# Two attention layers: the pass for the softmax maxima in pairs of 64-row matmuls on the halves of TensorE's array

## The chip, the cores and the metric

One Trainium2 chip, one of its cores. The metric is the device time of one execution in microseconds, taken as the median of several runs.

## What is computed

Two layers over 2048 tokens of width 128, in float32. Layer 0 is a Mamba block (projections, a causal convolution, a selective scan over 16 states, gates) followed by causal attention and a mixture of experts. Layer 1 is causal attention again and a second mixture of experts. Both attentions have 16 heads of width 8:

```python
scores = einsum('bhqd,bhkd->bhqk', q, k)          # causal, T = 2048
attn = softmax(where(causal, scores, neg), axis=-1)
ctx = einsum('bhqk,bhkd->bhqd', attn, v)
```

## The kernel before, in words

The five engines have a program each, which go through the stages in one order (lines 2042 to 2092): Mamba, attention 0, experts 0, attention 1, experts 1. The change touches the two attentions and a table of constants.

**Parts.** q and k are split into three bf16 parts each (`split`, L1382), whose products of part by part add up to the float32 product. A head has 8 channels, so 9 products of parts make 72 rows of contraction (`ROWS`, L28). SP stores the parts to DRAM (L937, L939) and loads them per head with the rows repeated: `eq`, `ek` for the scores and `mq`, `mk` for the maxima, each doubly buffered (`load`, L943; 6 DMAs for a buffer). `eq` has three more rows, the negative row maxima, against ones in `ek`: 75 rows.

**Maximum pass.** For each head the kernel first finds the largest score of every query. Query tiles of 128 lie on the output's partitions, up to 512 keys along a PSUM bank. The causal half has 34 banks' worth of products (`MAX_PIECES`, L630): 24 of whole 512-column products, and 10 of diagonal ones, 6 of which hold two products side by side. PE writes a piece to one of four banks of psum_b, the ring (`ring`, L901; `ring_piece`, L1121; L1126), and DVE reads it to one maximum per query (`max_read`, L1396: L1406 whole, L1403 with the causal mask). After the last piece of a head DVE splits the maxima (L1459 to L1463), PE turns them (L1130), and SP takes them through DRAM into `eq` (`maxrow`, L950).

**Scores and context.** The second computation has keys on the partitions: 36 score pieces a head (`SCORES`, L599; L1138, with the mask added by L1141) go to three banks of psum_a; ACT takes the exponential (L1315); PE multiplies by the values (`context`, L1144; L1157, f32, 10 sets a head, four 32-column groups of the array side by side), with a column of ones for the sum. ACT reads finished chunks (L1306). Once per pair of heads PE sums the four groups (L1167) and turns the result (L1174), and DVE divides (L1476, L1479).

**Order.** `step_order` (L639) writes out what PE does in a head: 36 slots, each with one score piece (three ahead of its exponential), maxima as they fall due by DVE's estimated time (`vector_time`), then the sum or turn, then a context set if its last exponential belongs to this slot. The maxima of a step are pieces 17 to 33 of the next head and 0 to 16 of the one after. All engines follow the same list: PE waits before each ring piece until the bank's last content is read (`ring_wait`, L1118), DVE until it is filled. Heads run in pairs, the six middle pairs in a hardware loop (L1213). Before the loop a first ring (`FIRST_RING`, L695) and early pieces (`early_piece`, L1041) make the first head's maxima; their rows come from a matmul of 8-row parts with `spread_rows` (L1038), a table that POOL writes at the start (L257 to L263), read out by ACT (L1262, L1268).

Of the kernel before, what the change touches and what calls it, by code (L numbers as in the profile page):

```python
# [12 lines left out]
P = 128  # L13
# [3 lines left out]
CW = 512  # L17
# [10 lines left out]
ROWS = 9 * HD  # L28
E0, F0, CAP = 16, 512, 2 * (T // 16)
# [8 lines left out]
def program(nc, a, out):  # L38

    with ExitStack() as ctx:  # L40
# [33 lines left out]
        spread_rows = sb("spread_rows", [HD, 2, 3, 9 * HD], BF16)  # L74
# [152 lines left out]
        def constants_pool(e):  # L227
# [31 lines left out]
            blocks = spread_rows[:, :, :, :].rearrange("p w i (r j d) -> p w i r j d", r=3, d=HD)  # L259
# [379 lines left out]
        def step_order(first=False, turns=False, maxima=True, early=True, scores=True):  # L639
# [7 lines left out]
            order = []  # L647
# [5 lines left out]
            total = sum(vector_time(x) for x in queue)  # L653
            done = 0
            for t in range(NSC):
# [13 lines left out]
            return order + queue  # L669

        def ring_of(order):
            return [x for x in order if x[0] in ("max", "maxrow", "sum", "turn")]
# [258 lines left out]

        def att_sync(e, s):
            for c in range(NC):
                cols = slice(c * CW, (c + 1) * CW)
                e.wait_ge(s.qk_split, c + 1)
                for i in range(3):
                    e.dma_start(s.q_dram[:, i, :, cols], s.parts[:, 0, i, cols]).then_inc(s.parts_stored, 16)  # L937
                for i in range(5):
                    e.dma_start(s.k_dram[:, i, :, cols], s.parts[:, 1, i % 3, cols]).then_inc(s.parts_stored, 16)  # L939
# [3 lines left out]
            def load(q, k, h, b, done):  # L943
                for r in range(3):
                    e.dma_start(q[24 * r:24 * r + 24, b, :],
                                s.q_dram[bass.ds(h, 1), :, :, :].rearrange("a i d t -> (a i d) t")).then_inc(done, 16)
                    e.dma_start(k[24 * r:24 * r + 24, b, :],
                                s.k_dram[bass.ds(h, 1), r:r + 3, :, :].rearrange("a i d t -> (a i d) t")).then_inc(done, 16)
# [7 lines left out]
            def step(h, b, load_max=True):  # L956

                e.wait_ge(s.context_done, NS_H * (h + 1))
                load(s.eq, s.ek, h + 1, 1 - b, s.e_loaded[1 - b])
                maxrow(h + 1, 1 - b)  # L960
                if load_max:
                    load(s.mq, s.mk, h + 3, 1 - b, s.m_loaded[1 - b])

            load(s.mq, s.mk, 1, 1, s.m_loaded[1])
            e.wait_ge(rows_made, 2 * NC * (s.L + 1))
            load(s.eq, s.ek, 0, 0, s.e_loaded[0])
            maxrow(0, 0)
            load(s.mq, s.mk, 2, 0, s.m_loaded[0])
# [3 lines left out]
            for h in range(NH - 4, NH - 1):  # L972
                step(h, h % 2, load_max=h + 3 < NH)
# [52 lines left out]
        def att_pe(e, s):  # L1026
# [14 lines left out]
            def early_piece(x):  # L1041
# [6 lines left out]
                if kind == "rows":  # L1048
                    spread(early_bank(at)[0:ROWS, :], k, c).then_inc(early_filled, 1)
                else:  # L1050
                    e.wait_ge(rows_made, s.L * 2 * NC + 2 * (c + 1))
                    for i, c, width, place in MAX_PIECES[k][0]:
                        m = e.matmul(early_bank(at)[:, place:place + width], s.mq[0:ROWS, 0, i * P:(i + 1) * P],
                                     s.mk[0:ROWS, 0, c * CW:c * CW + width], start=True, stop=True)
                    m.then_inc(early_filled, 1)

            for what, c in s.order:
# [15 lines left out]
                elif what in ("rq", "rk"):  # L1073
                    w = ("rq", "rk").index(what)
                    e.wait_ge(s.qkv_read, NC)
                    i = spread(psum_b[0:ROWS, w * CW:(w + 1) * CW], w, c)
# [1047 lines left out]
```

## Time and profile before

| what | us |
|---|---|
| runs: median of 3 | 1723.74 (1720.43 to 1726.5) |
| profiled execution, span | 1721.0 |
| mean granted TensorE clock over it | 0.917 of full |
| one middle pair of heads (of 6 a layer) | 53.46 |
| PE / DVE / ACT busy in such a pair | 53.46 / 47.1 / 41.2 |

The profiled execution is given by its span from the first to the last instruction; that is 2.7 us below the median of the runs and lies within their range. Engines are PE (matmul), PEld (weight load), DVE, ACT, POOL and SP. A line such as L1126 is a line of the kernel before.

### The profile page before, as it was taken

The numbers are of one execution on the slowest core, as the hardware profiler recorded it, in microseconds if no ns is written. First come the engines' busy times: TensorE is split into PE (matmuls) and PEld (weight loads), VectorE is DVE, ScalarE is ACT, GpSimd is POOL, SyncE is SP. The second block draws the span as 40 slices with busy tenths as digits, with TensorE's granted clock in tenths as the row PEclk, the third lists the DMA queues.
The fourth block names the chain that finished last, engine by engine and source line by source line (L and its number), as shares of the span: only waits on it lengthen the run. The fifth ranks groups of instructions, "written<-read, shape, count | busy, mean of one in ns | idle before, by whom it ended". The sixth has DMA issues, their size and how long they took to land.

```text
span 1721.0 us, 29297 instructions
## 1 busy us (share of the span) xinstructions
PE 1485.9 (86%) x8521; PEld 686.7 (40%) x8522; DVE 1259.4 (73%) x2865; ACT 939.4 (55%) x1851; POOL 440.4 (26%) x304
## 2 busy tenths in 40 slices
PE   6757566789999999999639568999999999889998
PEld 3222122332334443443338432434434433356665
DVE  7699999678888888885282258888888888044444
ACT  3743323253777777777613251877777777641221
POOL 6479979321101011010135450000110101100000
PEclk9888999976999999999859865999999999979999
DMA  3112212041211112110073243111121111000001
GB/s 79 40 49 84 75 62 87 0 121 34 57 44 42 46 38 56 42 42 15 32 218 63 52 100 82 37 50 43 42 56 42 42 42 29 1 19 19 19 18 34
DMA packets 64436, 88.42 MB, mean 51 GB/s; under 512 B 13656, under 2 KB 47648, under 8 KB 64224
## 3 DMA queue, kind: packets, MB, share of 16 engines
q1 hardware_dynamic: 62320, 83.37, 17.1%
q0 software_dynamic: 2048, 4.20, 1.8%
q8 instruction: 35, 0.57, 0.1%
q14 instruction: 33, 0.27, 0.1%
HBM read 74.36 MB, written 13.17 MB: 51 GB/s over the span
## 4 chain that ended last, share of the span: by engine, by line
PE 70%; DVE 19%; ACT 6%; POOL 2%; issue 2%; DMA 1%; DVEq 0%; SPq 0%; POOLq 0%; ACTq 0%
PE psum_a L1157 17%; PE psum_a L1138 16%; PE psum_b L1126 13%; DVE arena L589 6%; DVE arena L556 4%; PE psum_a L1920 4%; PE psum_b L1920 4%; PE psum_b L1929 2%; ACT psum_a L480 2%; POOL arena L1672 2%; PE psum_a L1929 2%; PE psum_a L1141 2%; DVE extra L1406 2%; PE psum_a L309 2%; ACT arena L1315 1%
## 5 line engine op out<-in xcount | busy, mean ns | idle before, releaser
L1315 ACT ACTIVATE arena<-psum_a 128x512 f32<-128x512 f32 (+3 forms) x1280 | 594.2, 538 | 139.0 <-PE psum_a L1138 72.8
L1406 DVE TENSOR_REDUCE extra<-psum_b 128x1 f32<-128x512 f32 x768 | 487.5, 683 | 56.3 <-PE psum_b L1126 51.3
L1138 PE MATMUL psum_a<-arena 75*128 75x512 bf16 (+3 forms) x1280 | 418.0, 354 | 3.3 <-ACT arena L1315 2.1
L1126 PE MATMUL psum_b<-arena 72*128 72x512 bf16 (+2 forms) x1234 | 400.4, 362 | 3.3 <-DVE extra L1406 2.3
L1157 PE MATMUL psum_a<-arena,extra 128*32 128x512 f32 (+5 forms) x2944 | 313.4, 509 | 1.8 <-ACT arena L1315 1.4
L1403 DVE CUSTOM_DVE_ANT_0 extra<-psum_b,mask_q 128x128 bf16<-128x128 f32 (+3 forms) x512 | 225.0, 486 | 44.6 <-PE psum_b L1126 28.8
L1138 PEld LDWEIGHTS psum_a<-arena 75*128 75x128 bf16 x1280 | 119.3, 98 | 281.5 <-ACT arena L1315 206.6
L1002 POOL TENSOR_TENSOR arena<-arena 128x512 f32<-128x512 f32 x64 | 81.4, 1272 | 400.3 <-ACT arena L1306 269.5
L294 POOL TENSOR_TENSOR arena<-arena,extra 128x1024 f32<-128x1024 f32 x48 | 170.7, 3570 | 41.4 <-DVE arena L589 29.2
L1126 PEld LDWEIGHTS psum_b<-arena 72*128 72x128 bf16 x1234 | 114.5, 99 | 105.0 <-DVE extra L1406 13.9
L1157 PEld LDWEIGHTS psum_a<-arena,extra 128*32 128x32 f32 x2944 | 82.3, 108 | 120.1 <-ACT arena L1315 52.2
L1306 ACT ACTIVATE arena<-psum_a 128x512 f32<-128x512 f32 x128 | 76.4, 597 | 94.6 <-PE psum_a L1157 94.6
L987 POOL COPY extra<-arena 128x128 f32 (+1 forms) x32 | 9.5, 301 | 414.3 <-PE psum_a L1157 414.3
L394 PE MATMUL psum_b<-arena,ident 128*128 128x512 f32 x192 | 100.6, 662 | 16.3 <-DVE arena L566 10.9
L1141 PE MATMUL psum_a<-mask_k,ident_bf 128*128 128x128 bf16 x512 | 100.7, 223 | 0.0
L480 ACT ACTIVATE psum_a<-arena,a_neg 128x1024 f32<-128x1024 f32 x32 | 35.8, 1118 | 108.6 <-DVE arena L589 108.6
L384 PE MATMUL psum_a<-arena,select 96*128 96x512 bf16 x64 | 20.3, 399 | 69.8 <-DVE arena L556 68.8
L556 DVE TENSOR_TENSOR arena<-arena,psum_a 128x2048 f32<-128x2048 f32 x32 | 72.4, 2262 | 1.8 <-PE psum_a L384 1.8
L1920 PE MATMUL psum_a<-arena 128*128 128x512 f32 x144 | 67.2, 611 | 0.0
L394 PEld LDWEIGHTS psum_b<-arena,ident 128*128 128x128 f32 x192 | 39.8, 212 | 63.0 <-issue 45.0
L1920 PE MATMUL psum_b<-arena 128*128 128x512 f32 x144 | 64.8, 593 | 0.0
L1141 PEld LDWEIGHTS psum_a<-mask_k,ident_bf 128*128 128x128 bf16 x512 | 51.0, 100 | 31.9 <-issue 1.6
(321 smaller groups left out, 1734.2 us busy)
## 6 DMA issues: line engine op xcount, KB each, us to landing
arena<-q_parts SPq DMA_DIRECT2D x186, 96.0 KB
arena<-k_parts SPq DMA_DIRECT2D x186, 96.0 KB
extra<-c_rows SPq DMA_DIRECT2D x32, 512.0 KB, 3.6
arena<-in_L_ffn_fc_w_dram SPq DMA_DIRECT2D x32, 256.0 KB, 5.4
k_parts<-arena SPq DMA_DIRECT2D x40, 128.0 KB, 2.4
q_parts<-arena SPq DMA_DIRECT2D x24, 128.0 KB, 2.4
arena<-in_L_ffn_w_dram SPq DMA_DIRECT2D x24, 128.0 KB, 2.2
expert_outputs<-arena SPq DMA_DIRECT2D x16, 128.0 KB, 1.8
```

The lines of the kernel that those rows point to most:

```text
L294: e.tensor_tensor(hc[step % 2][m], hs[step % 2][:, m, :], c_rows[step % NCB], ALU.mult).then_inc((hc0_done, hc1_done)[m], 1)
L394: i = e.matmul(psum_b[:, m * HALF + c * CW:m * HALF + (c + 1) * CW], ident[:, :], hc[step % 2][m][:, c * CW:(c + 1) * CW], start=(step % N ...
L556: e.tensor_tensor(dBu[step % 2], du[:, :, h * HALF:(h + 1) * HALF], psum_a[:, 0:HALF].unsqueeze(1).to_broadcast([P, NM, HALF]), ALU.mult). ...
L589: e.tensor_tensor_scan(hs[step % 2][:, m, :], (dA0, dA1[step % 2])[m], dBu[step % 2][:, m, :], start, ALU.mult, ALU.add).then_inc(scan_don ...
L1126: m = e.matmul(ps[:, at:at + width], s.mq[0:ROWS, b, i * P:(i + 1) * P], s.mk[0:ROWS, b, c * CW:c * CW + width], start=True, stop=True)
L1138: m = e.matmul(score_bank(p)[:, at:at + width], s.ek[0:ROWS + 3, b, j * P:(j + 1) * P], s.eq[0:ROWS + 3, b, (c + 1) * CW - width:(c + 1) * ...
L1141: m = e.matmul(score_bank(p)[:, at:at + P], ident_bf[:, :], mask_k[:, :], start=False, stop=True)
L1157: m = e.matmul(context_bank[32 * g:32 * g + 32, left:right], s.vs[:, b, j, :], probabilities(s, b, kind, quad, k, CW)[:, left:right], star ...
L1315: m = e.activation(probabilities(s, b, kind, quad, k, width), score_bank(p)[:, at:at + width], ACT.Exp)
L1403: m = e.tensor_tensor_reduce(unread[:, at:at + length], ps[:, at:at + length], mask_q[:, 2 * CW - length:], 1.0, NEG, ALU.add, ALU.max, s. ...
L1406: m = e.tensor_reduce(s.mpart[:, i, c:c + 1], ps[:, at:at + length], AX.X, ALU.max)
L1920: i = e.matmul(ps[:, (KH * m + k) * CW:(KH * m + k + 1) * CW], w[:, b, k * P:(k + 1) * P], xfT[:, c * CW:(c + 1) * CW], start=True, stop=True)
```

## The change

The maxima use 8 of the 9 products of parts (the smallest, last part by last part, is left out), which makes 64 rows, stored twice: rows 0 to 63 and 64 to 127. The first parts are stored in DRAM in another order for it, and a head's load of `mq` and `mk` becomes 12 DMAs. `step_order` puts maxima in groups of two ("burst"), which may span the end of a head, and places them after the contexts of a slot. PE waits once for both banks, writes the first piece from the first copy and the second from the second copy. The ring keeps its four banks. The first ring and the early pieces use the first copy, one piece at a time. `spread_rows` becomes 128 columns wide, written in 32 small copies, and ACT reads 128 rows of it instead of 72. Scores, exponentials, contexts and DVE's reads stay as they were.

```diff
+COPIES, TILE_ROWS = 2, 8 * HD
+MAX_ROWS = COPIES * TILE_ROWS
+MAX_PARTS = ((2, 0, 1, 2, 0, 1, 0, 1), (0, 1, 2, 1, 2, 0, 0, 1))
...
             for w in range(2):
-                for i in range(3):
-                    e.tensor_copy(blocks[:, 0, i, i, :, :] if w == 0 else blocks[:, 1, i, :, i, :],
-                                  ident_bf[0:HD, 0:HD].unsqueeze(1).to_broadcast([HD, 3, HD])).then_inc(consts_ready, 1)
-        SPREADS = 19
+                for r in range(COPIES):
+                    for j, i in enumerate(MAX_PARTS[w]):
+                        e.tensor_copy(spread_rows[:, w, i, r * TILE_ROWS + j * HD:r * TILE_ROWS + (j + 1) * HD],
+                                      ident_bf[0:HD, 0:HD]).then_inc(consts_ready, 1)
+        SPREADS = 13 + 16 * COPIES
...
-            total = sum(vector_time(x) for x in queue)
-            done = 0
+            groups = []
+            for x in queue:
+                if x[0] == "max" and groups and groups[-1][0][0] == "max" and len(groups[-1]) < COPIES:
+                    groups[-1].append(x)
+                else:
+                    groups.append([x])
+
+            def group_time(group):
+                return sum(vector_time(x) for x in group)
+            total = sum(group_time(group) for group in groups)
+            slots = NSC if early else 3 * NSC // 5
+            order, done = [], 0
             for t in range(NSC):
                 p = t + LOOK
                 if p < NSC or scores:
                     order.append(("scores", p % NSC, p // NSC))
-                while queue and done < total * (t + 1) / (NSC if early else 3 * NSC // 5):
-                    done += vector_time(queue[0])
-                    order.append(queue.pop(0))
                 if turns and t == SUM_SLOT:
                     order.append(("sum", 0, 0))
                 if turns and t == TURN_SLOT:
...
                     if SET_SLOT[n] == t:
                         order.append(("context", n, 0))
-            return order + queue
+                due = total * (t + 1) / slots
+                while groups and done < due:
+                    group = groups.pop(0)
+                    done += group_time(group)
+                    order += [group[0]] if group[0][0] != "max" else [("burst", [(n, ahead) for _, n, ahead in group], 0)]
+            assert not groups
+            return order
...
+        Q_ORDER = (2, 0, 1)
+        MAX_LOADS = 6 * COPIES * 16
...
+            def load_max(h, b):
+                for r in range(COPIES):
+                    for j in range(3):
+                        rows = slice(TILE_ROWS * r + 3 * HD * j, min(TILE_ROWS * r + 3 * HD * (j + 1), TILE_ROWS * (r + 1)))
+                        e.dma_start(s.mq[rows, b, :],
+                                    s.q_dram[bass.ds(h, 1), j // 2:3, :, :].rearrange("a i d t -> (a i d) t")).then_inc(s.m_loaded[b], 16)
+                        e.dma_start(s.mk[rows, b, :],
+                                    s.k_dram[bass.ds(h, 1), j + j // 2:j + 3, :, :].rearrange("a i d t -> (a i d) t")).then_inc(s.m_loaded[b], 16)
...
-            def ring_piece(h, b, n, x):
-
-                ps, kind, k = ring(n), x[0], x[1]
-                if kind == "max":
-                    for i, c, width, at in MAX_PIECES[k][0]:
-                        m = e.matmul(ps[:, at:at + width], s.mq[0:ROWS, b, i * P:(i + 1) * P], s.mk[0:ROWS, b, c * CW:c * CW + width],
-                                     start=True, stop=True)
-                else:
-                    e.wait_ge(s.maxrow_split, h + 1)
-                    m = e.transpose(ps[:, 0:64].bitcast(BF16), s.mparts[:, :], ident_bf[:, :])
+            def max_piece_of(b, n, k, copy):
+
+                rows = slice(TILE_ROWS * copy, TILE_ROWS * (copy + 1))
+                for i, c, width, at in MAX_PIECES[k][0]:
+                    m = e.matmul(ring(n)[:, at:at + width], s.mq[rows, b, i * P:(i + 1) * P], s.mk[rows, b, c * CW:c * CW + width],
+                                 start=True, stop=True)
                 m.then_inc(s.ring_filled, 1)
...
+                    elif what == "burst":
+                        if (0, 2) in k:
+                            e.wait_ge(s.m_loaded[b], MAX_LOADS * (pair + 1 + b))
+                        ring_wait(first_piece(kind, pair, b) + idx + len(k) - 1)
+                        for copy, (n, after) in enumerate(k):
+                            max_piece_of((b + after) % 2, phase(kind, b) + idx + copy, n, copy)
+                        idx += len(k)
```

## Rows read from the trace of the kernel before

**Rows 1.** The profile's page: busy, slices, costliest groups

```profile
PE 1485.9 (86%) x8521; PEld 686.7 (40%) x8522; DVE 1259.4 (73%) x2865; ACT 939.4 (55%) x1851; POOL 440.4 (26%) x304
...
PE   6757566789999999999639568999999999889998
...
DVE  7699999678888888885282258888888888044444
...
L1406 DVE TENSOR_REDUCE extra<-psum_b 128x1 f32<-128x512 f32 x768 | 487.5, 683 | 56.3 <-PE psum_b L1126 51.3
...
L1126 PE MATMUL psum_b<-arena 72*128 72x512 bf16 (+2 forms) x1234 | 400.4, 362 | 3.3 <-DVE extra L1406 2.3
...
L1403 DVE CUSTOM_DVE_ANT_0 extra<-psum_b,mask_q 128x128 bf16<-128x128 f32 (+3 forms) x512 | 225.0, 486 | 44.6 <-PE psum_b L1126 28.8
```

**Rows 2.** Windows, L1476 to L1476: us, PE, PEld, DVE, ACT, POOL busy, clock, DMA, GB/s

```profile
478.78:532.24 53.46, 53.46 (x392) 21.38 (x390) 47.11 (x130) 41.20 (x89) 5.63 (x6) 1.00 0.18 46
...
692.63:746.10 53.47, 53.47 (x392) 21.40 (x390) 47.11 (x130) 41.21 (x89) 5.63 (x6) 1.00 0.17 45
```

**Rows 3.** Timeline of PE: start, us, what

```profile
542.00 0.38 PE L1138 MATMUL psum_a<-arena 75*128 75x512 bf16 x1
...
542.65 0.38 PE L1126 MATMUL psum_b<-arena 72*128 72x512 bf16 x1
542.96 1.07 PE L1157 MATMUL psum_a<-arena,extra 128*32 128x512 f32 x8
543.96 0.39 PE L1138 MATMUL psum_a<-arena 75*128 75x512 bf16 x1
...
560.76 0.22 PE L1141 MATMUL psum_a<-mask_k,ident_bf 128*128 128x128 bf16 x1
560.82 0.22 PE L1138 MATMUL psum_a<-arena 75*128 75x128 bf16 x1
```

**Rows 4.** Chain of waits in the last stage: start, us, what

```profile
1536.96 3.44 PE psum_a L1920 x8
```

**Rows 5.** Line L1038 (min/median/max ns), and its first instruction in the timeline of PE

```profile
L1038 PE MATMUL psum_b<-arena,spread_rows x48: 374/374/638, 351.6 to 1039.4; 8*72 8x512 bf16 x48
...
351.65 0.40 PE L1038 MATMUL psum_b<-arena,spread_rows 8*72 8x512 bf16 x1
```

**Rows 6.** Timeline of PE around 8-row products, and the window there

```profile
378.79 0.61 PE L1053 MATMUL psum_b<-arena 72*128 72x512 bf16 x1 [0.36 <-DVE extra L1406]
379.33 1.49 PE L1038 MATMUL psum_b<-arena,spread_rows 8*72 8x512 bf16 x3
380.75 0.61 PE L1053 MATMUL psum_b<-arena 72*128 72x128 bf16 x2
...
378.80:380.80 2.00, 2.00 (x5) 0.51 (x6) 1.22 (x2) 0.00 (x0) 0.00 (x0) 0.50 0.62 178
```

**Rows 7.** DVE in the first ring (timeline), and the exponential's group by form

```profile
391.69 7.25 DVE L1406 TENSOR_REDUCE extra<-psum_b 128x1 f32<-128x512 f32 x12
...
L1315 ACT ACTIVATE arena<-psum_a 128x512 f32<-128x512 f32 x56 | 30.1, 600 | 5.1 <-PE psum_a L1138 4.6
```

**Rows 8.** Timeline of SP's DMA issues, twice, and the first scores

```profile
383.39 0.36 SPq L945 DMA_DIRECT2D arena<-q_parts  x1
...
409.35 0.64 PE L1138 MATMUL psum_a<-arena 75*128 75x512 bf16 x1
...
594.19 0.30 SPq L947 DMA_DIRECT2D arena<-k_parts  x1
600.66 0.30 SPq L945 DMA_DIRECT2D arena<-q_parts  x1
```

**Rows 9.** Timeline of POOL at the start

```profile
22.13 1.28 POOL L262 COPY spread_rows<-ident_bf 8x24 bf16<-8x24 bf16 x6
...
36.27 0.60 POOL L273 CAST arena<-arena 32x512 bf16<-32x512 f32 x1 [11.98 <-ACT arena L416]
```

**Rows 10.** Waits of DVE in one middle pair: total us, times, longest

```profile
DVE extra L1406 <- PE psum_b L1126: 3.4, 11, 0.6
```

More of the change, by code:

```diff
@@ L646, in vector_time @@
                 return 200
-            order = []
             queue = [("max", n, 1) for n in range(AHEAD_MAX, NMAX)] if maxima else []
@@ L668, in step_order @@
                         order.append(("context", n, 0))
-            return order + queue
-        def ring_of(order):
-            return [x for x in order if x[0] in ("max", "maxrow", "sum", "turn")]
+                due = total * (t + 1) / slots
[5 more added lines that the diff above has]
+            return order
+        def ring_of(order):
+            ring = []
+            for what, k, ahead in order:
+                if what == "burst":
+                    ring += [("max", n, after) for n, after in k]
+                elif what in ("maxrow", "sum", "turn"):
+                    ring.append((what, k, ahead))
+            return ring
         PAIRS = NH // 2
@@ L935, in att_sync @@
                 e.wait_ge(s.qk_split, c + 1)
-                for i in range(3):
-                    e.dma_start(s.q_dram[:, i, :, cols], s.parts[:, 0, i, cols]).then_inc(s.parts_stored, 16)
+                for i, part in enumerate(Q_ORDER):
+                    e.dma_start(s.q_dram[:, i, :, cols], s.parts[:, 0, part, cols]).then_inc(s.parts_stored, 16)
                 for i in range(5):
@@ L954, in maxrow, with step @@
                 e.dma_start(s.eq[ROWS:ROWS + 3, b, :], s.m_dram[b, :, :].rearrange("(i t) p -> i (t p)", i=3)).then_inc(s.maxrow_loaded[b], 16)
-            def step(h, b, load_max=True):
+            def step(h, b, load_with_max=True):
                 e.wait_ge(s.context_done, NS_H * (h + 1))
-                load(s.eq, s.ek, h + 1, 1 - b, s.e_loaded[1 - b])
+                load(h + 1, 1 - b)
                 maxrow(h + 1, 1 - b)
-                if load_max:
-                    load(s.mq, s.mk, h + 3, 1 - b, s.m_loaded[1 - b])
-            load(s.mq, s.mk, 1, 1, s.m_loaded[1])
+                if load_with_max:
+                    load_max(h + 3, 1 - b)
+            load_max(1, 1)
             e.wait_ge(rows_made, 2 * NC * (s.L + 1))
-            load(s.eq, s.ek, 0, 0, s.e_loaded[0])
+            load(0, 0)
             maxrow(0, 0)
-            load(s.mq, s.mk, 2, 0, s.m_loaded[0])
+            load_max(2, 0)
             with e.Fori(0, NH // 2 - 2) as i:
@@ L972, in att_sync @@
             for h in range(NH - 4, NH - 1):
-                step(h, h % 2, load_max=h + 3 < NH)
+                step(h, h % 2, load_with_max=h + 3 < NH)
         def att_pool(e, s):
@@ L1052, in early_piece @@
                     for i, c, width, place in MAX_PIECES[k][0]:
-                        m = e.matmul(early_bank(at)[:, place:place + width], s.mq[0:ROWS, 0, i * P:(i + 1) * P],
-                                     s.mk[0:ROWS, 0, c * CW:c * CW + width], start=True, stop=True)
+                        m = e.matmul(early_bank(at)[:, place:place + width], s.mq[0:TILE_ROWS, 0, i * P:(i + 1) * P],
+                                     s.mk[0:TILE_ROWS, 0, c * CW:c * CW + width], start=True, stop=True)
                     m.then_inc(early_filled, 1)
@@ L1189, in step @@
                         context(h, b, k)
-                    else:
-                        if what == "max" and ahead == 2 and k == 0:
-                            e.wait_ge(s.m_loaded[b], 96 * (pair + 1 + b))
+                    elif what == "burst":
[5 more added lines that the diff above has]
+                        idx += len(k)
+                    else:
                         ring_wait(first_piece(kind, pair, b) + idx)
@@ L1198, in step @@
                         else:
-                            ring_piece(h + ahead, (b + ahead) % 2, phase(kind, b) + idx, (what, k))
+                            maxrow_piece(h + ahead, phase(kind, b) + idx)
                         idx += 1
@@ L1203, in att_pe @@
                 if (kind, k, ahead) == ("max", 0, 2):
-                    e.wait_ge(s.m_loaded[1], 96)
+                    e.wait_ge(s.m_loaded[1], MAX_LOADS)
                 ring_wait(AHEAD + n)
-                ring_piece(ahead - 1, ahead - 1, AHEAD + n, (kind, k))
+                if kind == "max":
+                    max_piece_of(ahead - 1, AHEAD + n, k, 0)
+                else:
+                    maxrow_piece(ahead - 1, AHEAD + n)
             e.wait_ge(s.e_loaded[0], 96)
@@ L1267, in last_rows @@
                     e.wait_ge(s.filled, s.at[what, c])
-                    e.activation(dst[0:ROWS, 0, c * CW:(c + 1) * CW], psum_b[0:ROWS, w * CW:(w + 1) * CW], ACT.Copy).then_inc(rows_made, 1)
+                    e.activation(dst[0:MAX_ROWS, 0, c * CW:(c + 1) * CW], psum_b[0:MAX_ROWS, w * CW:(w + 1) * CW], ACT.Copy).then_inc(rows_made, 1)
             if s.L == 0:
```

22 lines of the change are left out of this document (12 added, 10 removed).

## The prediction

> **What bounds the kernel now.** I read the profile's first page: busy shares, the 40 slices and the costliest groups [rows 1]. Two stretches (slices 11 to 18 and 26 to 34) show PE at 9 throughout and DVE at 8: the two attention layers. PE's group there that the change touches is the maxima (L1126, 400.4 us), and DVE's largest groups read them (L1406, L1403).
>
> Then the steady loop, one middle pair of heads per stretch [rows 2]: 53.46 us for two heads, 26.73 a head, the same each time at full clock. PE is busy all of it, DVE 47.1, ACT 41.2. A busy PE could hide waits, since ends are modelled, so I read starts [rows 3]: from 542.00 to 542.65 three full 512-column bf16 matmuls start (of 75, 72 and 75 rows; the two between the rows shown are like them), so 0.217 each, and no longer step stands in that stretch except at one kind of place. PE's own stream is the bound; DVE would be next at 47.1/2 = 23.5 a head, ACT at 20.6.
>
> The exception is the edge of a context set, where the array goes from 128-column products to 32-column ones and back. Into it: 542.65 to 542.96, 0.31 for a product worth 0.217, so **0.093** lost. The set's 8 instructions hold the array 1.00. They are two passes of four at once: a 512-column f32 pass alone takes 3.44/8 = 0.43 [rows 4], two make 0.86, the offsets between the four some 0.04, so the way out loses about **0.10**.
>
> **The change, part by part.** A head has 34 banks of maxima. Before, each 512-column one costs 0.217. After, they come as 16 bursts of two (rows 0 to 63 and 64 to 127) and 2 of one, laid out by the new step_order.
>
> *The second piece of a burst.* No row shows two products on different array rows at once. Bounds: 0.006 us, if halves behave as the four column groups, of which 8 instructions fit in 1.00 us [rows 3]; 0.217 if they queue. I take the first, being nearest in kind. The Trainium skill's page "TensorE: Matmul & The Clock Gate" (Measured speedup vs the span model) puts another tile at about 4 ns; an estimate by it moves a head by 16 x 2 ns.
>
> *The first product after a change of shape* takes 0.40 against the 0.374 median of its line [rows 5], 0.026 more (the 8-row spreads L1038). So a double burst costs 0.217 + 0.026, or 0.243 with the 0.006 inside it, against 2 x 0.2175 = 0.435: 0.192 saved, 16 times 3.07. Three bursts have a first copy of two products (128 and 384 columns), behind which the second copy must queue 128 columns, 0.055 each: minus 0.17. Two singles lose 0.026 each: minus 0.05. Saved per head: **2.85 us**.
>
> *The switches.* Scores stay 75 rows on the whole array, so a burst is an island of 64-row products. Is an edge between row heights priced as one between column widths? Between 75 rows and the 128 of the mask (L1138, L1141) it is free: 128 columns from 560.76 to 560.82, 0.06 [rows 3]; between 72 and 75 too, at 0.217. But between 72 and 8 rows it isn't [rows 6]: at half clock, where 512 columns take 0.427, L1053 to L1038 takes 0.54 (0.11 lost), and three L1038 up to the next L1053 take 1.42 for 1.28 (0.14). So bounds: zero, and 0.11 and 0.14. I take 0.093 and 0.10, what full clock charges for the column edge; 64 rows fill half the array as 8 do a part of it. The Trainium skill's page "TensorEngine Tiling (Array Packing)" (Key Properties) says that a change of tiling mode drains the engine while a change of tile does not; our rows agree for columns, and for 8 rows. Its Theoretical Speedup table promises up to 2x for a contraction of 64 or less; an estimate by that alone is 34 x 0.217 / 2 = 3.7 us a head, which is the first rival below.
>
> Counting in the order: of a head's 18 bursts 14 stand between scores and add an edge in and one out (0.193); 4 stand right behind a context set and add one edge (0.10). That is 32 edges where the head had 20: 14 x 0.193 + 4 x 0.10 = **3.10 us**. A burst between scores gains nothing (0.243 + 0.193 = 0.436 for 0.435); one behind a context gains 0.09.
>
> Net per head: 3.10 - 2.85 = **+0.25 us**. There are 14 such heads a layer, 28 in all: +7.0. In the last pair the first step has 9 bursts, 8 of them doubles: 8 x 0.192 - 0.03 = 1.51 saved, 16 edges 1.54 paid: zero. The last step has no maxima. Low end (0.006 and the bare 0.093 both ways, no 0.026): -0.3 a head, -8. High end (0.11 and 0.14): 14 x 0.25 + 4 x 0.14 = 4.06, +1.2 a head, +34.
>
> *DVE* keeps the same 40 reads a head ((768 + 512) / 32), so its 47.1 stays; the 9th product dropped costs or gains nothing, as columns set the time of a matmul. The first ring (31 pieces before the first scores) has single pieces only and is paced by DVE (12 reads in 7.25 us [rows 7]): no change.
>
> *Loads.* A head's load of maxima rows goes from 6 to 12 DMAs on SP's queue, each issue about 0.4: 2.7 us longer. It ended at 594.5 and the next step's loads came at 600.66 [rows 8], so 3 us are left; if that cover went, the exponent rows of the next head would come later by the remainder, and they are needed only half a step on. At the start it moves head 0's load from 383.4 to 385.9, wanted for scores at 409. DMA share would go from 0.18 to some 0.23.
>
> *POOL* writes 32 small blocks instead of 6 (1.28 for 6, so 6.8): 5.5 later, and POOL sat idle 11.98 us before 36.27 [rows 9]. Nothing. Without that idle it would delay the B/C split and mamba's start by as much.
>
> *Order.* Contexts now stand ahead of the maxima of their slot. A context waits for the same exponential as the score before it in the queue, so it waits no more. But three score slots with one burst take 3 x 0.22 + 0.44 = 1.1, where they took 1.3, and a score bank is reused when its exponential is done: 0.38 for the score [rows 3] and 0.60 for the exponential [rows 7], some 1.0. Just enough; what it could cost lies inside rival 3.
>
> **Sum.** The execution shown spans 1721.0; with +7.0 it is 1728. The median of the runs, 1723.74, lies 2.7 above that span, so 1731 by the median.
>
> **Rivals.**
> 1. *Edges of row height are free* (chance 0.12), as 72 to 75 rows are. Then 2.85 a head comes back, until DVE stops it at 23.5 and its own waits: 2.6 x 28 = 73, so 1651. For it: that free edge. Against: the 8-row edge [rows 6]. Halfway (0.05 an edge; 0.11): 1.3 x 28 = 36, 1687. These end on the other side.
> 2. *Halves don't run at once* (0.05): the change doesn't do what it says. The second piece costs 0.2: 16 x 0.192 x 28 = 86 more plus 3 for the last pair, 1820. Against it: column groups do run at once. It is decided by the start of the second copy, 0.006 or 0.217 behind the first.
> 3. *The two-bank wait becomes the bound* (0.12). A burst waits until both its banks are read, and scores and contexts are queued behind it on PE. DVE needs 2 x 0.6 for a burst; at four places a head two bursts stand one score apart, 0.66 us. If each makes PE wait 0.2: 0.8 x 28 = 22 on top, 1753. For it: DVE is at 88%. Against: DVE's L1406 now waits for PE 11 times a pair, up to 0.6 [rows 10]. It decides from where DVE has more than one burst unread when PE comes to the next.
>
> **The numbers.** Forecast case 0.60, at 1731, its own range 1715 to 1757. The range reaches down to the halfway case and up to the half-clock prices and rival 3: 1686 to 1757, leaving out free edges, queued halves and some tails. This kernel's measurement tells 0.3% (5.2 us) from no change: under 1718.6 lie rival 1 (0.23) and a sliver of the forecast case, 0.26; within, 0.22 from the forecast case; over 1728.9 its rest 0.35, rivals 2 and 3: 0.52.
>
> **What would show it.** A middle pair at 54.0 (window between the reciprocals L1476); second copies 0.006 behind the first; 0.31 from a score to a burst and from a burst to a score; PE never waiting for DVE; L1130 and the reads unchanged. Wrong: a score-to-burst step of 0.22 (rival 1), a copy 0.2 behind (rival 2), PE steps over 0.4 released by L1406 (rival 3), or pairs bound by ACT.

## The result, and the profile after

| what | before | after |
|---|---|---|
| runs: median of 4 each, us | 1722.09 (1719.23 to 1726.5) | 1710.15 (1709.82 to 1710.33) |
| profiled execution, span | 1721.0 | 1708.4 |
| mean granted TensorE clock | 0.917 | 0.914 |
| one middle pair of heads | 53.46 | 53.01 |

The change makes the kernel faster: ratio 0.9931, 95% interval 0.9912 to 0.9949, or 11.9 us (8.8 to 15.2). The forecast was 7 us slower, and 1710.15 also lies below the forecast case's own range (1715 to 1757). Lines have moved: L1126 is now L1158, scores L1172 (were L1138), mask L1175, contexts L1191 (L1157), maxrow transpose L1165 (L1130), DVE's reads L1448 and L1445 (L1406 and L1403).

The page of the kernel after: busy time, and the groups that answer to [rows 1].

```profile
PE 1479.2 (87%) x8522; PEld 628.0 (37%) x8522; DVE 1263.6 (74%) x2865; ACT 956.0 (56%) x1851; POOL 450.5 (26%) x330
...
L1448 DVE TENSOR_REDUCE extra<-psum_b 128x1 f32<-128x512 f32 x768 | 486.3, 684 | 50.9 <-PE psum_b L1158 42.7
...
L1158 PE MATMUL psum_b<-arena 64*128 64x384 bf16 (+2 forms) x1234 | 241.3, 367 | 3.3 <-DVE extra L1448 2.3
...
L1445 DVE CUSTOM_DVE_ANT_0 extra<-psum_b,mask_q 128x128 bf16<-128x128 f32 (+3 forms) x512 | 222.8, 486 | 35.7 <-PE psum_b L1158 29.9
```

The maxima's busy time fell by 159 us (400.4 to 241.3), and PE's whole by 7. Busy time is the union of overlapping instructions, so a group that now runs two at once looks 40% cheaper; what it saved is read from starts, not from this row.

Windows of the kernel after (columns as in [rows 2]): a middle pair; all six middle pairs of layer 0; from there to the end of that layer's attention; a stretch in it; the same end in layer 1.

```profile
529.86:582.87 53.01, 53.01 (x393) 17.44 (x391) 47.20 (x129) 42.29 (x89) 5.63 (x6) 1.00 0.29 63
...
476.86:794.37 317.51, 317.51 (x2340) 104.60 (x2338) 282.01 (x768) 253.70 (x529) 33.82 (x36) 1.00 0.26 60
794.37:833.78 39.41, 33.59 (x238) 10.87 (x236) 4.54 (x15) 29.98 (x65) 5.07 (x4) 0.98 0.01 2
...
799.00:802.40 3.40, 3.28 (x27) 1.03 (x24) 0.09 (x1) 3.30 (x7) 0.00 (x0) 1.00 0.05 11
...
1445.92:1485.18 39.26, 33.43 (x238) 10.71 (x236) 4.56 (x15) 29.99 (x65) 5.08 (x4) 0.99 0.00 1
```

And of the kernel before, the stretches of layer 0 that answer to the second, third and fourth ([rows 2] shows single pairs).

```profile
478.78:799.13 320.35, 320.35 (x2340) 128.26 (x2339) 281.59 (x767) 247.02 (x529) 33.81 (x36) 1.00 0.17 44
799.13:842.00 42.87, 36.00 (x238) 10.92 (x236) 4.54 (x14) 30.01 (x65) 5.07 (x4) 0.91 0.01 2
...
803.40:806.80 3.40, 3.39 (x12) 0.56 (x12) 0.22 (x1) 1.20 (x3) 0.00 (x0) 0.51 0.05 11
```

Two gains stand apart. The six middle pairs are 2.84 us shorter (0.24 a head), and as much again in layer 1. The end of layer 0 is 3.5 shorter, and that of layer 1 1.8 (41.04 to 39.26). Of the span's 12.6 us the two loops hold 5.7, the two stretches ahead of a loop's first division 1.4, the two ends 5.3. The remaining 0.2 is a balance: the start up to the last 8-row product is 1.0 shorter, the stretch from the end of layer 0 to the last 8-row product of layer 1 is 0.6 shorter, and the last experts are 1.4 longer, with their half-clock stretches at other places.

Timeline of PE after, four places: a burst between scores, two bursts whose first copy holds two products (the first of them behind a maxrow transpose), and the end of layer 0.

```profile
547.08 0.61 PE L1172 MATMUL psum_a<-arena 75*128 75x512 bf16 x2
547.62 0.39 PE L1158 MATMUL psum_b<-arena 64*128 64x512 bf16 x2
547.94 0.39 PE L1172 MATMUL psum_a<-arena 75*128 75x512 bf16 x1
548.26 0.75 PE L1191 MATMUL psum_a<-arena,extra 128*32 128x320 f32 x12
...
559.60 0.39 PE L1158 MATMUL psum_b<-arena 64*128 64x128 bf16 x3
559.92 0.61 PE L1172 MATMUL psum_a<-arena 75*128 75x512 bf16 x2
560.46 0.39 PE L1158 MATMUL psum_b<-arena 64*128 64x128 bf16 x3
560.78 0.39 PE L1172 MATMUL psum_a<-arena 75*128 75x512 bf16 x1
...
797.20 1.06 PE L1191 MATMUL psum_a<-arena,extra 128*32 128x512 f32 x8
798.62 0.22 PE L1165 MATMUL psum_b<-ident_bf,extra 128*128 128x128 bf16 x1 [0.36 <-DVE extra L1505]
```

A group's 0.39 for two 512-column products says that they lie over each other: one alone is 0.39 as well. The burst from 547.62 to the next score takes 0.32. Two scores and the edge take 0.54 to 547.62. The first of the two stands behind a context set and holds PE for 0.227, so the step into the burst is 0.31 (0.311 in the trace's unrounded starts). The burst with three products also takes 0.32 (559.60 to 559.92). No row of PE in the middle pair has a wait; the 0.36 stands at the end of the layer.

### The profile page after: what moved, and what is told of

The parts are those of the page before. It is cut to its first block, busy times and chain, and to the rows that moved or that the text cites. A ratio compares the mean times of both kernels' runs of the same rounds, so it can differ in the third digit from the quotient of the medians.

```text
span 1708.4 us, 29312 instructions
## 1 busy us (share of the span) xinstructions
PE 1479.2 (87%) x8522; PEld 628.0 (37%) x8522; DVE 1263.6 (74%) x2865; ACT 956.0 (56%) x1851; POOL 450.5 (26%) x330
## 4 chain that ended last, share of the span: by engine, by line
PE 70%; DVE 19%; ACT 6%; POOL 2%; issue 2%; DMA 1%; DVEq 0%; SPq 0%; POOLq 0%
PE psum_a L1172 18%; PE psum_a L1191 17%; PE psum_b L1158 10%; DVE arena L592 6%; DVE arena L559 4%; PE psum_a L1962 4%; PE psum_b L1962 4%; PE psum_b L1971 2%; ACT psum_a L483 2%; POOL arena L1714 2%; PE psum_a L1971 2%; PE psum_a L1175 2%; DVE extra L1448 2%; PE psum_a L312 1%; ACT arena L1357 1%
## 5 line engine op out<-in xcount | busy, mean ns | idle before, releaser
L1357 ACT ACTIVATE arena<-psum_a 128x512 f32<-128x512 f32 (+3 forms) x1280 | 600.9, 538 | 150.8 <-PE psum_a L1172 73.7
L1448 DVE TENSOR_REDUCE extra<-psum_b 128x1 f32<-128x512 f32 x768 | 486.3, 684 | 50.9 <-PE psum_b L1158 42.7
L1172 PE MATMUL psum_a<-arena 75*128 75x512 bf16 (+3 forms) x1280 | 382.5, 356 | 3.1 <-ACT arena L1357 1.8
L1191 PE MATMUL psum_a<-arena,extra 128*32 128x512 f32 (+5 forms) x2944 | 312.5, 508 | 1.7 <-ACT arena L1357 1.4
L1445 DVE CUSTOM_DVE_ANT_0 extra<-psum_b,mask_q 128x128 bf16<-128x128 f32 (+3 forms) x512 | 222.8, 486 | 35.7 <-PE psum_b L1158 29.9
L1158 PE MATMUL psum_b<-arena 64*128 64x384 bf16 (+2 forms) x1234 | 241.3, 367 | 3.3 <-DVE extra L1448 2.3
L1172 PEld LDWEIGHTS psum_a<-arena 75*128 75x128 bf16 x1280 | 105.5, 97 | 240.3 <-ACT arena L1357 119.8
L1158 PEld LDWEIGHTS psum_b<-arena 64*128 64x128 bf16 x1234 | 60.0, 94 | 248.3 <-DVE extra L1448 98.7
L397 PE MATMUL psum_b<-arena,ident 128*128 128x512 f32 x192 | 102.6, 674 | 16.3 <-DVE arena L569 10.9
L1191 PEld LDWEIGHTS psum_a<-arena,extra 128*32 128x32 f32 x2944 | 82.1, 108 | 70.7 <-issue 39.3
L1175 PE MATMUL psum_a<-mask_k,ident_bf 128*128 128x128 bf16 x512 | 98.8, 223 | 0.0
L2057 DVE TENSOR_TENSOR arena<-arena,psum_a 128x1024 f32<-128x1024 f32 x18 | 22.0, 1221 | 52.6 <-ACT arena L2023 52.6
```

The lines of the kernel that those rows point to most:

```text
L397: i = e.matmul(psum_b[:, m * HALF + c * CW:m * HALF + (c + 1) * CW], ident[:, :], hc[step % 2][m][:, c * CW:(c + 1) * CW], start=(step % N ...
L1158: m = e.matmul(ring(n)[:, at:at + width], s.mq[rows, b, i * P:(i + 1) * P], s.mk[rows, b, c * CW:c * CW + width], start=True, stop=True)
L1172: m = e.matmul(score_bank(p)[:, at:at + width], s.ek[0:ROWS + 3, b, j * P:(j + 1) * P], s.eq[0:ROWS + 3, b, (c + 1) * CW - width:(c + 1) * ...
L1175: m = e.matmul(score_bank(p)[:, at:at + P], ident_bf[:, :], mask_k[:, :], start=False, stop=True)
L1191: m = e.matmul(context_bank[32 * g:32 * g + 32, left:right], s.vs[:, b, j, :], probabilities(s, b, kind, quad, k, CW)[:, left:right], star ...
L1357: m = e.activation(probabilities(s, b, kind, quad, k, width), score_bank(p)[:, at:at + width], ACT.Exp)
```

## The experiments

Each kernel ran beside the kernel before on the same chip, and its ratio is estimated over those runs; it can differ by 0.1 to 0.2% from the quotient of the two medians. Windows and timelines are of one execution each. A diff is against the kernel before or after as said.

### Order alone, all heads

The kernel before with the new `step_order` only (72 rows, one piece at a time, pieces of a group behind each other).

```diff
+                if x[0] == "max" and groups and groups[-1][0][0] == "max" and len(groups[-1]) < 2:
...
-                while queue and done < total * (t + 1) / (NSC if early else 3 * NSC // 5):
-                    done += vector_time(queue[0])
-                    order.append(queue.pop(0))
...
                         order.append(("context", n, 0))
+                due = total * (t + 1) / slots
+                while groups and done < due:
+                    group = groups.pop(0)
+                    done += group_time(group)
+                    order += group
```

> The kernel before (72 rows, whole array) with only the new step order: groups of two pieces, contexts ahead of the maxima of their slot. Theory A (the loop gained by the halves alone, the end of a layer by the order): a middle pair stays at 53.46 us, since it has the same 42 edges; PE's idle time before the last L1130 falls from 1.31 to about 0.4 us, and the stretch from the loop's last reciprocal (L1476) to the layer's last one falls from 42.9 and 41.0 to 39 to 40; in all 3 to 6 us faster than before. Rival B (the order saves in the loop): the pair falls below 53.2. Rival C (the end of the layer gained because its maxima were on halves): its end stays at 41 to 43 and the time within 1 us of before.

Measured: 1718.4 for 1724.27, ratio 0.9981 (0.9963 to 1.0), so 3.3 us faster by an interval that just reaches none. Its middle pair, a window:

```profile
531.02:584.55 53.53, 53.53 (x392) 21.47 (x391) 47.05 (x129) 42.23 (x89) 5.62 (x6) 1.00 0.17 45
```

The loop gains nothing (53.53 for 53.46). The two ends of a layer's attention take 39.43 and 39.76, near the 39.41 and 39.26 of the change. So the loop's gain isn't the order's. The ends are shorter without any halves, and the next run puts the new order there alone.

### The new order in the last pair only

The kernel before, with the order of the run above where a step writes no maxima ahead (the last pair), and the old order elsewhere.

```diff
+            if early or not maxima:
+                order = []
...
+                return order + queue
```

> The kernel before, with the new order in the first step of each layer's last pair of heads alone (contexts ahead of the maxima of their slot); 72 rows, the loop untouched. Theory (the end of a layer gained by the order): a middle pair stays at 53.46 us; PE idles about 0.4 us instead of 1.31 before the last maxrow transpose; the stretch from the loop's last reciprocal to the layer's last falls from 42.9 and 41.0 to 39 to 40, with no half-clock stretch right behind that idle time; 2.5 to 5 us faster in all. Rival: the end gains under 1 us and the whole is the same.

Measured: 1716.12 for 1720.41, ratio 0.9978 (0.9969 to 0.9987), 3.8 us faster; both ends 39.42. To see why, first the kernel before, timeline of PE at the end of layer 0 and of layer 1:

```profile
801.88 0.22 PE L1141 MATMUL psum_a<-mask_k,ident_bf 128*128 128x128 bf16 x1
803.41 0.26 PE L1130 MATMUL psum_b<-ident_bf,extra 128*128 128x128 bf16 x1 [1.31 <-DVE extra L1463]
803.60 1.08 PE L1157 MATMUL psum_a<-arena,extra 128*32 128x512 f32 x4
...
838.09 1.93 PE L1167 MATMUL psum_b<-arena,sum_groups 128*32 128x512 f32 x8 [2.15 <-POOL arena L1002]
...
1462.40 0.22 PE L1130 MATMUL psum_b<-ident_bf,extra 128*128 128x128 bf16 x1 [1.31 <-DVE extra L1463]
```

then this kernel at the end of layer 0, timeline and window:

```profile
803.32 1.06 PE L1188 MATMUL psum_a<-arena,extra 128*32 128x512 f32 x8
...
804.70 0.22 PE L1161 MATMUL psum_b<-ident_bf,extra 128*128 128x128 bf16 x1 [0.31 <-DVE extra L1494]
...
836.76 1.07 PE L1198 MATMUL psum_b<-arena,sum_groups 128*32 128x512 f32 x8 [2.15 <-POOL arena L1033]
```

```profile
800.42:839.84 39.42, 33.65 (x238) 10.81 (x236) 4.55 (x15) 30.10 (x65) 5.09 (x4) 0.98 0.01 2
```

Before, the transpose of the last maxima waits 1.31 us for DVE's split with a context set queued behind it. In the new order that set runs first and covers 1 us of the wait. That is 0.95 to 1.0 an end. In layer 0 the granted clock of the 3.4 us behind the long idle was 0.51 (half, 1.2 GHz), which gives back another 1.7; in layer 1, after the same 1.31, it wasn't. What is left, 0.8 in layer 0 and 0.6 in layer 1, is mostly the clock at the other end of the stretch. The sum of the four groups there (eight products) takes 1.93 in layer 0 and 1.40 in layer 1 of the kernel before, where half clock had set in before or during it, and 1.07 in both layers of this kernel, where it had not: 0.9 and 0.3. Some 0.3 in layer 1 stays open. So of the 5.1 us by which the two windows are shorter, 2 are the idle time that the new order covers and some 2.9 are clock. Nothing here shows that the order brings the part at the sum; it moves with where the half-clock stretches fall.

### Both pieces of a burst from one copy

The kernel after, with the second piece read from rows 0 to 63 as well: the same edges and order, the overlap gone.

```diff
-                            max_piece_of((b + after) % 2, phase(kind, b) + idx + copy, n, copy)
+                            max_piece_of((b + after) % 2, phase(kind, b) + idx + copy, n, 0)
```

> The changed kernel with both pieces of a burst taken from the first copy (rows 0 to 63), so that they queue. If the second piece costs nothing because it runs on the other half: 0.213 us more for each of 32 double bursts, a middle pair at 53.0 + 6.8 = 59.8, and about 1708 + 14 x 6.8 + 2 x 1.7 = 1807 us. Rival (the second half was not what saved): the pair stays near 53 to 55. The first product of a burst should then show what follows it at 0.225 us, not 0.243 as I had assumed.

Measured, one run: 1809.16 beside 1724.27. Window of a middle pair, and timeline of PE at a burst:

```profile
544.40:604.18 59.78, 59.78 (x391) 18.29 (x390) 47.67 (x130) 42.90 (x90) 5.62 (x6) 1.00 0.25 56
```

```profile
560.46 0.39 PE L1158 MATMUL psum_b<-arena 64*128 64x512 bf16 x1
...
561.16 0.60 PE L1158 MATMUL psum_b<-arena 64*128 64x512 bf16 x2
561.69 0.34 PE L1172 MATMUL psum_a<-arena 75*128 75x384 bf16 x1
```

The burst from 561.16 is 0.60 long and holds PE 0.53, for 0.39 and 0.32 with two copies. A pair has 32 bursts of two: (59.78 - 53.01) / 32 = 0.2116 saved by the second half of the array in each, of a possible 0.2175. The second copy costs almost nothing: its product starts 0.003 to 0.004 behind the first in the trace of the change. The Trainium skill's page "TensorE: Matmul & The Clock Gate" (Measured speedup vs the span model) says about 4 ns; by that rule, the trace agrees.

### Single pieces with the old order

The kernel after, one piece at a time from the first copy, and the maxima moved ahead of the contexts as in the diff of the next run: the 64 rows with nothing of the overlap, and the most edges.

```diff
-                if x[0] == "max" and groups and groups[-1][0][0] == "max" and len(groups[-1]) < COPIES:
+                if x[0] == "max" and groups and groups[-1][0][0] == "max" and len(groups[-1]) < 1:
```

> The changed kernel's 64 rows, but one piece at a time from the first copy, in the order of the kernel before: nothing runs at once, and nearly every piece is an island. 149 edges a middle pair instead of the 42 of before. Theory: an edge costs 0.0985 us wherever it stands, so 53.46 + 107 x 0.0985 = 64.0 us a pair, and 1721 + 14 x 10.5 + 2 x 3 = 1875 us. Rival (an edge is dear only around two products at once, or was mis-sized): under 60 a pair.

Measured, one run: 1935.01 beside 1722.21. Windows: a middle pair, and the first ring with what follows it.

```profile
605.32:669.62 64.30, 64.30 (x391) 20.26 (x390) 48.52 (x130) 43.70 (x88) 5.62 (x6) 1.00 0.24 52
...
371.00:535.00 164.00, 156.85 (x509) 34.98 (x509) 91.23 (x232) 61.13 (x123) 14.07 (x10) 0.50 0.23 51
```

Written out, the order of a middle pair changes shape 42 times before and 149 here: (64.30 - 53.46) / 107 = 0.101 an edge, which includes that the first product after an edge is slower. The expectation for the pair (64.0) held. That for the whole did not: for 164 us the granted clock was half, where the change has 0.81 as a mean over its own first heads (380 to 477 us), and the like came again ahead of layer 1. I can't say why the clock stayed low.

### Maxima ahead of contexts

The kernel after, with the maxima of a slot placed before the contexts, where the old order had them.

```diff
                     order.append(("scores", p % NSC, p // NSC))
+                due = total * (t + 1) / slots
+                while groups and done < due:
...
                     if SET_SLOT[n] == t:
                         order.append(("context", n, 0))
-                due = total * (t + 1) / slots
-                while groups and done < due:
...
```

> The changed kernel with the maxima put before the contexts of their slot, as in the old order; halves kept. The loop has 104 edges a pair instead of 106, so theory A gives 52.8 to 53.0 for a middle pair; PE's idle time before the last maxrow transpose goes back to about 1.3 us and the end of a layer is 1 to 3.5 us longer, so 2 to 5 us slower than the changed kernel (about 1712 to 1715). Rival C: no difference to the changed kernel beyond 1 us.

Measured: 1726.68, ratio 1.0017 (1.0003 to 1.0032): the whole gain is gone. Windows of this kernel, a middle pair and a stretch at the end of layer 0, and timeline of PE at a maxrow in the loop and at the end:

```profile
534.59:588.44 53.85, 53.01 (x393) 17.41 (x391) 47.09 (x130) 41.49 (x89) 5.65 (x6) 1.00 0.27 62
807.60:821.20 13.60, 13.60 (x55) 3.22 (x55) 0.22 (x1) 7.19 (x14) 0.00 (x0) 0.50 0.02 4
```

```profile
537.34 0.23 PE L1165 MATMUL psum_b<-ident_bf,extra 128*128 128x128 bf16 x1
...
538.20 0.39 PE L1158 MATMUL psum_b<-arena 64*128 64x128 bf16 x3 [0.62 <-DVE extra L1445]
538.52 1.06 PE L1191 MATMUL psum_a<-arena,extra 128*32 128x512 f32 x8
...
807.53 0.22 PE L1165 MATMUL psum_b<-ident_bf,extra 128*128 128x128 bf16 x1 [1.35 <-DVE extra L1505]
```

I had expected 52.8 to 53.0 here, since this order has two edges fewer a pair. PE's busy time is 53.01 in a window of 53.85: it waits, in two places, most of it the 0.62 behind a maxrow, where DVE has the split of the maxima to do before its next reads. The context set (1.06) that now stands after this burst stands before it in the change, and no wait shows there. At the layer's end the idle of 1.35 is back, and behind it 13.6 us at half clock; with that and 3.4 us in layer 1 the ends take 46.45 and 42.72. This execution took 1734.99, 8.3 above the median, so the median run need not have had all of the 13.6; the 0.84 a pair repeats in the pairs of the loop. So contexts ahead of bursts are a part of why the halves pay at all.

### Each piece waits for its own bank

The run above, with one wait for each piece in place of one for two banks, the third rival's mechanism taken away.

```diff
-                        ring_wait(first_piece(kind, pair, b) + idx + len(k) - 1)
                         for copy, (n, after) in enumerate(k):
+                            ring_wait(first_piece(kind, pair, b) + idx + copy)
```

> e3_maxima_first (maxima ahead of contexts, halves) with one difference: each piece of a burst waits for its own bank, instead of both for the second one's. Theory (the 0.70 us wait of the burst behind the maxrow transpose is the two-bank wait, for a bank that DVE has not read yet, with a context queued behind it): at least half of it goes, a middle pair falls from 53.84 to 53.0 to 53.4. Rival (DVE is late in any case): the pair stays at 53.7 to 53.9, the second piece waiting instead of the first.

Measured, one run: 1733.37 beside 1722.21. Window of a middle pair:

```profile
534.68:588.51 53.83, 53.53 (x393) 17.68 (x391) 47.07 (x130) 41.49 (x89) 5.66 (x6) 1.00 0.28 62
```

The pair stays at 53.83: the first piece goes earlier and the second waits instead. DVE itself is late there; the shape of the wait is not the cause.

### All bursts beside contexts

With an edge at 0.1, the next thing to try is to place bursts where the shape changes anyway. The kernel after with the middle steps' bursts put by hand before and after contexts, 78 edges a pair for 106 (the form of the three plans below, too):

```diff
+        BEFORE_CONTEXT = {2: 1, 5: 1, 9: 1, 13: 1, 16: 1, 20: 1, 23: 1, 27: 1, 31: 1}
+        AFTER_CONTEXT = {2: 1, 5: 1, 9: 1, 13: 1, 16: 1, 20: 1, 23: 1, 27: 1, 31: 1, 35: 1}
...
+                if early:
+                    order += [item(group) for group in groups[at:at + BEFORE_CONTEXT.get(t, 0)]]
+                    at += BEFORE_CONTEXT.get(t, 0)
...
+                if early:
+                    order += [item(group) for group in groups[at:at + AFTER_CONTEXT.get(t, 0)]]
+                    at += AFTER_CONTEXT.get(t, 0)
+                    continue
```

> The changed kernel with all bursts of the loop beside contexts (one before and one behind), so 78 edges a pair instead of 106. If an edge costs 0.0985 us and nothing else binds: 28 x 0.0985 = 2.8 us less a pair, 50.2, and about 1708 - 14 x 2.8 = 1669 us. Rival D (four scores in a row outrun ACT, whose exponential holds a score bank for about 1.0 us): PE waits some 0.3 us in each stretch of four scores, 12 a pair, 3.6 us, so 53 to 54 a pair and 1708 to 1720. Rival E (two-bank wait on DVE): waits released by L1448.

Measured: 1742.56, ratio 1.0105 (1.0074 to 1.0136). Window of a middle pair, its waits (total, times, longest), and timeline of PE in a row of four scores:

```profile
534.43:589.59 55.16, 52.25 (x394) 17.49 (x393) 47.37 (x129) 41.18 (x89) 5.64 (x6) 1.00 0.27 60
```

```profile
PE psum_a L1184 <- ACT arena L1369: 2.0, 9, 0.3
```

```profile
543.98 0.82 PE L1184 MATMUL psum_a<-arena 75*128 75x512 bf16 x3
545.05 0.39 PE L1184 MATMUL psum_a<-arena 75*128 75x512 bf16 x1 [0.26 <-ACT arena L1369]
```

The fourth score would start 0.65 after the first of three and starts 1.07 after it: its bank is still being read by ACT. By the edges alone the pair would take 53.01 - 28 x 0.1 = 50.2; such steps, and bursts behind DVE, cost the other 5.0. In slot 13 no context stands, so two bursts came back to back there, which I had not meant.

### No four scores in a row

Twelve of 18 bursts beside contexts, six between scores, none leaving four scores in a row; 90 edges.

```diff
+        BEFORE_CONTEXT = {2: 1, 7: 1, 12: 1, 14: 1, 16: 1, 18: 1, 20: 1, 23: 1, 25: 1, 29: 1, 33: 1}
+        AFTER_CONTEXT = {2: 1, 5: 1, 9: 1, 12: 1, 20: 1, 23: 1, 27: 1, 35: 1}
```

> The changed kernel with the loop's bursts placed by hand: 12 of the 18 of a head beside a context, 6 between scores so that no four scores stand in a row; 90 edges a pair instead of 106. Theory (an edge costs 0.0985 us; ACT makes PE wait only where four scores stand in a row): 16 x 0.0985 = 1.6 us less a pair, 51.4, no PE wait over 0.1 us, and 1708 - 14 x 1.6 = 1686 us by span. Rival (ACT or DVE binds there in any order): waits of 0.2 us and more behind L1357 or L1448, and a pair at or over 53.0.

Measured: 1724.41, ratio 1.0017 (1.0004 to 1.0029). Window of a middle pair, and timeline of PE at a burst:

```profile
532.04:586.09 54.05, 52.20 (x394) 17.39 (x393) 46.95 (x129) 41.40 (x89) 5.64 (x6) 1.00 0.28 62
```

```profile
538.54 0.60 PE L1184 MATMUL psum_a<-arena 75*128 75x512 bf16 x2
539.52 0.39 PE L1170 MATMUL psum_b<-arena 64*128 64x512 bf16 x2 [0.37 <-DVE extra L1457]
```

The waits on ACT are gone, and bursts now wait for DVE instead, 2.7 us a pair by their starts. Without those it would be 51.3; 16 edges fewer at 0.1 say 51.4. The expectation that only ACT makes PE wait was wrong: DVE comes late where the bursts stand closer together.

### Four and six bursts moved

The plan of the change with four bursts a head (98 edges) or six (94) moved by a slot or two onto an existing change of shape, nothing else.

```diff
+        BEFORE_CONTEXT = {0: 1, 2: 1, 5: 1, 6: 1, 7: 1, 12: 1, 13: 1, 15: 1, 19: 1, 23: 1, 25: 1, 28: 1, 33: 1}
+        AFTER_CONTEXT = {9: 1, 20: 2, 27: 1, 31: 1, 35: 1}
```

> As d4, with four of the six moved (those by one slot to just ahead of a context): 98 edges a pair, 8 x 0.0985 = 0.8 us less, 52.2 a pair, 1708 - 11 = 1697 by span. Rival as for d4, with fewer clumps: 52.5 to 53.0.

```diff
+        BEFORE_CONTEXT = {0: 1, 2: 1, 5: 1, 7: 1, 12: 1, 15: 1, 19: 1, 23: 1, 25: 1, 28: 1, 33: 1}
+        AFTER_CONTEXT = {5: 1, 9: 1, 12: 1, 20: 2, 27: 1, 31: 1, 35: 1}
```

> The changed kernel with six of a head's 18 bursts moved by one or two slots to stand beside a context; the spacing for DVE nearly kept, no four scores in a row. 94 edges a pair instead of 106: 12 x 0.0985 = 1.2 us less, 51.8 a pair, 1708 - 17 = 1691 by span, if nothing waits. Rival (spacing by DVE's time is what the even order buys, as in d3): each clump of three bursts makes PE wait 0.2 to 0.4, six or more a pair, so 53 and over.

Measured: 1698.03, ratio 0.9874 (0.9859 to 0.989), and 1695.76, ratio 0.9863 (0.9847 to 0.988); both against 1720.41. Windows of a middle pair, of the first and of the second kernel:

```profile
526.75:578.91 52.16, 52.16 (x393) 17.54 (x391) 46.88 (x130) 41.96 (x89) 5.64 (x6) 1.00 0.28 64
```

```profile
529.99:581.78 51.79, 51.79 (x391) 17.56 (x390) 46.86 (x129) 41.29 (x89) 5.63 (x6) 1.00 0.28 64
```

(53.01 - 52.16) / 8 = 0.106 and (53.01 - 51.79) / 12 = 0.102 an edge, with PE never waiting, and both pairs as expected (52.2 and 51.8). The second kernel has the lowest median of this study.

## Why the prediction was wrong, step by step

**What held.** PE's stream sets the loop (busy in all of the 53.01). An edge between 64 and 75 rows is priced as one between column widths: starts of 0.311 into a burst and 0.318 to 0.320 out of it from its second product, for 0.31 both ways; counted over 107 edges 0.101. The Trainium skill's page "TensorEngine Tiling (Array Packing)" (Key Properties) has a change of tiling mode drain the engine; by that rule, the trace agrees, with 0.1 us for it. The page's up to 2x (Theoretical Speedup) is nearly there inside a burst, 0.2116 saved of 0.2175, and nearly gone in net, 0.45 of the 14.8 us that the maxima's 68 pieces hold in a pair. 32 more edges a head were counted right: the pair with both pieces from one copy has these edges and no overlap, so they cost (59.78 - 53.46) / 2 = 3.16 a head, 0.099 each (predicted 3.10). The last pair's zero held too (ends of 39.41 and 39.26 for 39.42 with the order alone). The second piece at 0.003 to 0.004 lay under my 0.006. None of the three rivals came. DVE (47.2) and the reads stayed.

**The step that failed: "saved per head: 2.85 us".** Two terms of it.
- *The first product after a change of shape, 0.026.* It came from 8-row products [rows 5] and is 0.009 to 0.010 for 64 rows (with both pieces from one copy, the first holds PE for 0.227). That much is already in the 0.099 an edge, so it isn't charged again to the burst: 0.2116 is saved for 0.192, 0.31 a head more. The trace before had a nearer row: the score behind the context set of [rows 3] starts at 543.96 and the product behind it 0.225 later, 0.008 over the 0.217.
- *Three bursts with two products in the first copy, -0.17, and two singles, -0.05.* The wait of 128 columns isn't there: such a burst takes 0.32 like any other. The reason is in the records of L1158 in the first 0.05 us of the burst at 559.60 (instructions, then min/median/max in ns, starts, forms), kernel after:

```profile
L1158 PE MATMUL psum_b<-arena x2: 226/306/386, 559.6 to 559.6; 64*128 64x128 bf16 x1, 64*128 64x512 bf16 x1
```

The 384-column product of the first half, issued second, has not begun; the 512-column one of the second half, issued third, has. Its start is 0.007 behind the first product, the other's 0.066, and all 36 bursts of this form in the six middle pairs of layer 0 show the same. The burst's 0.32 bears it out: had the 512 columns begun behind the 384-column product, they would have ended 0.06 later. I had taken the queue as strictly in order across the halves.

So a head saves 16 x 0.2116 = 3.39 and pays 3.16: -0.23, where I had +0.25. The loop shows 0.24 (2.84 / 12), and the starts and the single pieces give the price of an edge apart from this sum. The difference is 28 x 0.48 = 13.4 us, and it turned the sign. My low end of -0.3 a head held it; the choice of the middle did not.

**The order, costed at nothing.** I said that a context waits no more than before, which holds, and stopped there. What I missed is who stands behind the maxrow's wait at a layer's end: with contexts first, PE has 1 us of work there, and the half-clock stretch behind the idle doesn't come. The run with that edit alone is 3.8 us faster (2.2 to 5.3); by its windows 2 us of that are the idle time, and the rest is mostly clock. I read the loop's rows and not that 1.31 in a stretch that the new order touches as well. In the loop the same placement hides DVE's late split: 0.84 us a pair when it is taken away (53.85 for 53.01).

**The sum.** Shape and halves: the loops' 5.7 and 1.4 ahead of them, 7.1 us. Order at the ends: 3.8. Together 10.9 of the 11.9 measured, within its interval of 8.8 to 15.2; the last us is not assigned, and the half-clock stretches of other stages move by as much.

**Hidden work.** SP issues its 12 loads until 594.3, and the next step's come at 597.3: 3 us left, as forecast. The DMA share rose to 0.26 to 0.29, not to 0.23, and no wait came of it. On POOL only the size was off, 10.35 us for 32 blocks where I had 6.8. Timeline of POOL after:

```profile
22.42 10.35 POOL L265 COPY spread_rows<-ident_bf 8x8 bf16<-8x8 bf16 x32
32.71 0.19 POOL L2105 MEMSET zeros<- 128x128 f32 x1
...
34.66 0.60 POOL L276 CAST arena<-arena 32x512 bf16<-32x512 f32 x1 [1.00 <-ACT arena L419]
```

An idle of 11.98 [rows 9] is down to 1.00: still hidden, but three more such blocks (0.32 each) would use it up. The *three score slots in 1.1 us* for a bank that is free after 1.0 also held in the change, and failed as soon as four scores stood in a row.

## What to carry to other kernels

Before small matmuls are packed on parts of the array, count how often the shape changes and price each change; here it is 0.1 us, and two changes eat nearly a whole 512-column product (0.217), so a burst between full-array products gains 0.01 to 0.02, and the same burst beside an existing change 0.11. Move bursts onto existing changes by small steps, and keep the spacing that the readers behind them (DVE and ACT here) live from. Cost a reordering at the places where an engine already idles, not only in the steady loop.

## What the hardware showed beyond that

- A product on one half of the array starts ahead of an earlier issued one that queues on the other half (0.007 against 0.066 us behind the first product). The Trainium skill's page "TensorE: Matmul & The Clock Gate" (The mechanism) has matmuls start and end strictly in program order; for starts across the two halves, the measurement decides against it here.
- Idle of 1.31 to 1.36 us on PE stands ahead of the last maxrow transpose at eight ends of a layer. Behind five of them the granted clock was half: layer 0 of the kernel before (3.4 us), both layers with maxima first (13.6 and 3.4) and with a wait for each bank (3.4 and 6.8). Behind layer 1 of the kernel before and both layers with single pieces it wasn't. Behind the 0.31 to 0.36 of the new order, at the 16 ends of the other eight kernels, it never was.
- The eight 512-column f32 products of the sum, the same in every kernel, take 1.07 us at full clock and 1.93 at half; where the clock falls just there decides 0.9 us of a layer's end.
- With single pieces the clock stayed at half for 164 us of the first attention although PE was busy 157 of them. Why is open.
